# A four-layer recurrent and attention kernel: gate matmuls split 18 and 18, p ahead of the wait for base, three banks for turned scores

### What is the reference?

```python
x = x + attention0(x, cond)        # 16 heads of 8 channels over 256 positions, masked softmax
x = x + gru(cond, x)               # 128 time steps, state (8, 256)
x = x + rk4(cond, cond, x)         # 128 time steps, state q and p (8, 256)
x = x + attention3(x, cond)        # one head, repeated 16 times, masked softmax

def cell(h, x):                    # gru
    gi = x @ W_ih + b_ih
    gh = h @ W_hh + b_hh
    r = sigmoid(i_r + h_r); z = sigmoid(i_z + h_z)
    n = tanh(i_n + r * h_n)
    return (1 - z) * n + z * h

def derivative(q, p, drive):       # rk4 evaluates this four times a step
    dq = q - q**3 / 3 - p + drive + tanh(q) @ coupling.T + bias
    dp = 0.08 * (q + 0.7 - 0.8 * p)
    return dq, dp
# q, p = clip(q + DT/6*(dq1+2*dq2+2*dq3+dq4), -20, 20), and p alike
```

### What was edited?

In the recurrence (substep 2 changes as substep 1 does) the gate product is cut after three column blocks instead of four: 18 matmuls stand behind coupling 4 and 18 behind coupling 1 (before: 24 and 12). On VectorE the next p, which reads u and not base, waits for u by a semaphore of its own and is issued ahead of the wait for base. In substep 4 the second part of h is made behind the cubic and the third part of tanh, no longer ahead of them. In attention 0 the turned scores get three PSUM banks in place of two, and the products with V share one bank (two halves) in place of two. ScalarE's table for sigmoid is loaded ahead of the 12 evictions of the GRU's input product, no longer behind them.

```diff
-GRU_CUT = 4
+GRU_CUT = 3
...
-        s_bank, st_bank, ys_bank, turn_bank = bank[0:3], bank[3:5], bank[5:7], bank[7]
+        s_bank, st_bank, ys_bank, turn_bank = bank[0:3], bank[3:6], bank[6], bank[7]
...
         def y_bank(r):
-            return ys_bank[r % 2][:, D * (r // 2 % 2):D * (r // 2 % 2) + D]
+            return ys_bank[:, D * (r % 2):D * (r % 2) + D]
...
-                nc.scalar.activation(pt_of[n // GROUP % 2][:, n % GROUP, :], st_bank[n % 2], ACT.Exp).then_inc(pt_ready, 1)
+                nc.scalar.activation(pt_of[n // GROUP % 2][:, n % GROUP, :], st_bank[n % 3], ACT.Exp).then_inc(pt_ready, 1)
...
+            act.preload_act_table_set("sigmoid_and_others")
             act.wait_ge(prep_ready, 1)
             for m in range(2 * JT):
...
-            act.preload_act_table_set("sigmoid_and_others")
...
-            nc.vector.scalar_tensor_tensor(u[:], p[:], -BETA, q[:], ALU.mult, ALU.add)
+            nc.vector.scalar_tensor_tensor(u[:], p[:], -BETA, q[:], ALU.mult, ALU.add).then_inc(u_ready, 1)
...
             dve_base(dve, STEP[0])
+            dve.wait_ge(u_ready, n)
+            dve_next_p(dve, STEP[0], pv[0], pv[1]).then_inc(p_ready, 1)
             dve.wait_ge(base_ready, n)
-            dve_next_p(dve, STEP[0], pv[0], pv[1]).then_inc(p_ready, 1)
             dve.wait_ge(couple_ready, n)
             dve_next_q(dve, STEP[0], qe[1])
...
-            dve.wait_ge(base_ready, n)
+            dve.wait_ge(u_ready, n)
             dve_next_p(dve, STEP[2], pv[0], pv[3]).then_inc(p_ready, 1)
             dve.wait_ge(p_diff_ready, i + 1)
             nc.vector.scalar_tensor_tensor(p_sum[:], pv[2][:], 2.0, p_diff[:], ALU.mult, ALU.add).then_inc(p_sum_ready, 1)
+            dve.wait_ge(base_ready, n)
             dve.wait_ge(couple_ready, n)
             dve_next_q(dve, STEP[2], qe[3])
...
-            if more2:
-                dve_h_rest(dve, i + 2)
             dve_t_rest(dve, n)
             dve_cub(dve, n, qe[3])
             dve_t_part3(dve, n)
+            if more2:
+                dve_h_rest(dve, i + 2)
             dve_lin(dve, STEP[3], pv[3], lin_q4).then_inc(lin_ready, 1)
             dve.wait_ge(p_third_ready, i + 1)
             if more2:
+                dve.wait_ge(h_rest_ready, i + 3)
                 dve_h_part3(dve)
             dve.wait_ge(lin_ready, i + 1)
             dve_base(dve, STEP[3])
+            dve.wait_ge(u_ready, n)
+            dve_next_p(dve, STEP[3], p_third, p_raw).then_inc(p_raw_ready, 1)
             dve.wait_ge(base_ready, n)
-            dve_next_p(dve, STEP[3], p_third, p_raw).then_inc(p_raw_ready, 1)
             dve.wait_ge(couple_ready, n)
             dve_next_q(dve, STEP[3], q_raw)
...
-                if n >= 2:
-                    pe.wait_ge(pt_ready, n - 1)
+                if n >= 3:
+                    pe.wait_ge(pt_ready, n - 2)
...
-                if r >= 2:
-                    pe.wait_ge(y_copied, r - 1)
+                if r >= 1:
+                    pe.wait_ge(y_copied, r)
```

More of the change, by code:

```diff
@@ L215, in build @@
         gi_mm, gi_ready = sem("gi_mm"), sem("gi_ready")
+        u_ready = sem("u_ready")
         h_rest_ready, h_part3_ready, gh_ready, gi_slot_ready, gsum_ready = (
@@ L722, in dve_rk @@
                 dve_gru_sum(dve, i + 1)
+            dve.wait_ge(u_ready, n)
+            dve_next_p(dve, STEP[1], pv[0], pv[2]).then_inc(p_ready, 1)
             dve.wait_ge(base_ready, n)
-            dve_next_p(dve, STEP[1], pv[0], pv[2]).then_inc(p_ready, 1)
             dve.wait_ge(couple_ready, n)
@@ L850, in _ @@
             dve.wait_ge(xs_ready, B // 2)
-            nc.vector.memset(psum[:, 5:7, :], 0.0).then_inc(y_cleared, 1)
+            nc.vector.memset(psum[:, 6:7, :], 0.0).then_inc(y_cleared, 1)
             def row_max(m):
@@ L1047, in scores_t_wait @@
                     pe.wait_ge(vs_ready, 4)
-                if n >= 2:
-                    pe.wait_ge(pt_ready, n - 1)
+                if n >= 3:
+                    pe.wait_ge(pt_ready, n - 2)
             def scores_t_half(n, t):
                 b, at, hp = place(n)
-                mm = nc.tensor.matmul(st_bank[n % 2][:, D * t:D * t + D], ks[at:at + ROWS, hp, b, P * t:P * t + P],
+                mm = nc.tensor.matmul(st_bank[n % 3][:, D * t:D * t + D], ks[at:at + ROWS, hp, b, P * t:P * t + P],
                                       qs[at:at + ROWS, hp, b, :], start=True, stop=True)
```

### Where does the old version spend its time?

The page is one execution under the profiler, slowest core; times in us unless marked ns, Lnnn a source line. Parts: engine busy times, 40 slices in busy tenths (PEclk is TensorE's granted clock), DMA queues, the critical chain, the costliest instruction groups (busy, mean ns, idle before and its releaser), DMA issues.

```text
span 975.0 us, 48752 instructions
## 1 busy us (share of the span) xinstructions
PE 741.2 (76%) x18376; PEld 597.1 (61%) x18376; DVE 799.9 (82%) x5679; ACT 427.7 (44%) x2049; POOL 466.4 (48%) x2213
## 2 busy tenths in 40 slices
PE   4577777877777777777777777777777777777797
PEld 1322323346767677767677777777777777777574
DVE  5667766019999999999999999999999999999466
ACT  2346666344444444444444444444444444444321
POOL 6422222026565656565656565655565656565100
PEclk9779999585555555555555555555555555555799
DMA  8233100000000000000000000000000000000000
GB/s 227 81 100 96 46 4 5 1 1 3 5 4 5 4 4 4 4 4 4 3 5 4 4 4 4 4 5 3 5 4 4 4 4 4 5 4 4 1 17 28
DMA packets 9955, 17.59 MB, mean 18 GB/s; under 512 B 3450, under 2 KB 6328, under 8 KB 9592
## 3 DMA queue, kind: packets, MB, share of 16 engines
q1 hardware_dynamic: 8456, 13.03, 4.8%
q10 hardware_dynamic: 1264, 1.44, 0.4%
HBM read 4.62 MB, written 1.26 MB: 6 GB/s over the span
## 4 chain that ended last, share of the span: by engine, by line
DVE 63%; PE 14%; ACT 13%; issue 6%; SPq 2%; DMA 2%; ACTq 1%; POOL 0%; POOLq 0%; DVEq 0%
DVE tst L666 8%; DVE tst L670 7%; DVE cub L675 6%; DVE base L683 5%; ACT tst L500 5%; DVE u L661 4%; DVE p L686 4%; PE psum L1068 4%; DVE gsum L655 4%; ACT rz L482 3%; PE psum L1131 2%; DVE q L689 2%; DVE p_raw L686 2%; DVE lin_dp L696 2%; ACT pt L571 2%
## 5 line engine op out<-in xcount | busy, mean ns | idle before, releaser
L958 PE MATMUL psum<-tst,cpl_parts 128*128 128x8 bf16 x12288 | 412.6, 169 | 155.7 <-ACT tst L500 155.4
L958 PEld LDWEIGHTS psum<-tst,cpl_parts 128*128 128x128 bf16 x12288 | 371.3, 105 | 188.9 <-ACT tst L500 188.0
L942 PE MATMUL psum<-hst,whh_parts 128*128 128x24 bf16 (+2 forms) x4608 | 159.1, 174 | 7.1 <-DVE hst L651 2.7
L942 PEld LDWEIGHTS psum<-hst,whh_parts 128*128 128x128 bf16 x4608 | 143.6, 104 | 15.2 <-issue 6.0
L500 ACT ACTIVATE tst<-q 128x16 f32<-128x16 f32 x256 | 55.5, 217 | 176.4 <-DVE q L689 176.4
L666 DVE TENSOR_TENSOR tst<-tst 128x16 f32<-128x16 f32 x512 | 94.1, 184 | 29.2 <-ACT tst L500 19.7
L859 DVE TENSOR_REDUCE mx<-psum 128x2 f32<-128x512 f32 x128 | 85.4, 687 | 32.5 <-PE psum L1035 31.2
L670 DVE TENSOR_TENSOR tst<-tst 128x16 f32<-128x16 f32 x512 | 100.2, 196 | 0.0
L683 DVE SCALAR_TENSOR_TENSOR base<-cub,lin 128x16 f32<-128x16 f32 x512 | 86.1, 168 | 0.2
L503 ACT ACTIVATE sq<-q 128x16 f32<-128x16 f32 x384 | 78.6, 205 | 0.0
L360 POOL TENSOR_TENSOR lin_qd<-drive_half,q 128x16 f32<-128x16 f32 x128 | 28.5, 223 | 98.9 <-DVE q L773 98.5
(11 more groups left out here) (175 smaller groups left out, 1531.5 us busy)
## 6 DMA issues: line engine op xcount, KB each, us to landing
qs<-q_parts SPq DMA_DIRECT2D x48, 64.0 KB, 2.0
ks<-k_parts SPq DMA_DIRECT2D x48, 64.0 KB, 2.0
mask<-in_cond ACTq DMA_DIRECT2D x1, 1024.0 KB, 5.3
xn<-in_x SPq DMA_DIRECT2D x1, 1024.0 KB, 7.7
qs<-fill SPq DMA_DIRECT2D x2, 512.0 KB, 8.5
ks<-fill SPq DMA_DIRECT2D x2, 512.0 KB, 11.3
result<-qs SPq DMA_DIRECT2D x8, 128.0 KB, 1.7
whh<-in_L_cond_W_hh SPq DMA_DIRECT2D x1, 768.0 KB
```

The costliest lines, as they stand in the source:

```text
L942: mm = nc.tensor.matmul(gh_ps[:, j, 0:g, :], whh_parts[:, w, k, P * j:P * j + P], h_up[:, 0:g, k, :], start=(w == 0 and k == 0), stop=(w = ...
L958: mm = nc.tensor.matmul(couple_ps[:, o, :], cpl_parts[:, w, k, P * o:P * o + P], t_up[:, g, k, :], start=(g == 0 and w == 0 and k == 0), s ...
```

### How long did it take before?

| | us |
|---|---|
| median of 3 runs | 969.0 (968.47 to 976.77) |
| profiled execution | 976.91, its span 975.0 |
| stretch 60 to 225 us (attention 0 for the most part) | 165: PE busy 126.91, DVE 87.68, ACT 91.55; granted clock 0.87 |
| stretch 245 to 930 us (recurrence for the most part) | 685: PE busy 530.28, DVE 628.40, ACT 296.92, POOL 391.63; granted clock 0.51 |

### Faster or slower?

New time over old: 1.0267, so slower.

The changed kernel takes 1000.7 us (median of 4 runs, 998.91 to 1006.68) beside 970.75 us for the kernel before: a ratio of 1.0267 with a 95% interval of 1.0225 to 1.0309, slower by about 26 us. The forecast was 948 us. Beside the experiments the kernel before took 974.77 us (median; the first four experiments) and 973.98 us (the last two), and their ratios are to those runs.

A forecast was written before the change was run, and what follows sets the result against it. The prediction took the coupling product of 24 matmuls to release each new q in the recurrence, VectorE being nearly full. It summed 969 - 16 (recurrence) - 4 (attention) - 1 (table load) = 948 us, range 938 to 960.

The forecast's parts named there:

- TensorE is free earlier, so the first coupling and its q come 0.10 us earlier: First substep: with 18 gate matmuls instead of 24, the coupling waits for tanh alone, 0.10 us less a step.
- Without the wait for base q_raw follows the coupling by 0.04 us, and elsewhere q stays where it is: Fourth substep: no wait for base and the h remainder later, so q_raw follows the coupling by 0.04 us; 0.05 us less.
- Substeps two and three gain nothing: Recurrence: these substeps already end with the coupling, so the change gives them no gain.
- The second part of h behind the third part of tanh helps: Fourth substep: moving the h remainder there, together with dropping the wait for base, gives 0.05 us less.
- The ceiling of 0.15 us a step: Recurrence: the most the first and fourth substeps could save, 0.15 us x 128 = 19 us.
- Attention, 4 us from a third bank: Attention: a third bank removes part of TensorE's 8.5 us wait before turned scores; turns of y still wait for ScalarE.
- The table load, 1 us: ScalarE's earlier table load hides about 1 us.
- the 16 us forecast for the recurrence: 128 recurrent steps: 16 us taken of a 19 us ceiling, since the larger gate part is tight.
- gate matmuls that overrun the second tanh: Strongest way to be slower: 18 gate matmuls overrun by 0.15 us a step, 985 us; slower by over 1% had chance 0.03.

The follow-up runs named there:

- the first four experiments: Second wait added to the kernel before, 999.35 us; in the changed kernel, waits swapped, 972.9 us, or p behind base, 975.12 us; split alone in the kernel before, 964.85 us.
- the last two: Kernel before with split and late second part of h, 973.73 us; changed kernel with waits swapped and second part of h at its old place, 962.78 us.

### Why was the prediction wrong?

The main cause of the slower time (ratio 1.0267) is a second wait directly ahead of each q. The loop of a substep is q, tanh, coupling product, q; VectorE starts q when the coupling is done. Before, q stood behind the wait for the coupling alone, since the wait for base stood ahead of p, and it started 0.04 us after the coupling's last matmul (0.09 us in the fourth substep). The change issues p early and leaves the wait for base just ahead of the wait for the coupling. One of the two then is an instruction of VectorE's sequencer: in these kernels the one written second, here that for the coupling, which is met last; q is handed on only after it, 0.11 us behind the coupling. With nothing but that second wait added to the kernel before, a wait already met, the kernel took 999.35 us (ratio 1.0271, 1.0235 to 1.0307) beside 1000.7 us for the whole change (1.0267). With the two waits only swapped in the changed kernel it took 972.9 us (0.9999): 0.21 us a step, 27 us in all, hung on the order of two lines. The other parts of the change in the recurrence are smaller and add up with it. Taken in this order: a step took 5.412 us before; the split of the gate product took off 0.087, the late second part of h put on 0.063, the early p with the coupling's wait written first 0.000, and the order of the two waits 0.212, which makes the 5.600 us of the changed kernel.

The Trainium skill, "Perfetto Trace Analysis", section "Identifying Dependency Chains", says that an instruction which waits on several engines may have semaphore instructions inserted ahead of it with the further conditions. The trace agrees: 128 DVEq entries of 0.02 us stand at the line of the coupling's wait, in the chain with 0.04 us of issue behind them. The same page, section "Per-engine timelines", has an engine instruction wait in a queue behind the sequencer, already decoded, whereas a sequencer's instruction holds the next one back until it is done. The gaps agree: 0.04 us from the coupling's end to q where q carries that wait itself, 0.11 us where the sequencer does.

Point by point:

- **TensorE is free earlier, so the first coupling and its q come 0.10 us earlier.** Right in mechanism, too large in size. With the split 18 and 18 alone the coupling started 0.27 us behind tanh instead of 0.37, but its matmuls took 0.03 us longer, so the first substep fell by 0.066 us; the fourth fell by 0.023 us, which was not foreseen. The kernel took 964.85 us (0.9897, 0.9857 to 0.9937), 11 us less over the 128 steps. The 18 matmuls behind the first coupling fitted ahead of the second tanh: that substep stayed at 1.330 us.
- **Without the wait for base q_raw follows the coupling by 0.04 us, and elsewhere q stays where it is.** This is the step that failed. The wait was not taken away; in all four substeps it was moved from p to q, and its cost there was put at nothing: the prediction counted only when each semaphore is reached and took a met wait for free. In the changed kernel q came 0.11 us after the coupling in the first three substeps instead of 0.04, and 0.12 us instead of 0.09 in the fourth.
- **Substeps two and three gain nothing.** They gained nothing, and lost 0.071 and 0.077 us by that gap, which is 19 us over 128 steps, the larger part of the 24 us that the recurrence grew by. In the first substep the later q took back more than the coupling, which started 0.07 us earlier, had gained: it grew by 0.03 us.
- **The second part of h behind the third part of tanh helps.** Wrong in sign. Moved on top of the split, it raised the fourth substep from 1.376 to 1.444 us and the kernel to 973.73 us (0.999, 0.9961 to 1.0019), which takes back most of the split's gain. The third part of h got a second wait with the move and started 0.11 us after the second part had ended, and base and q wait behind it. In the changed kernel this bounds the fourth substep: base ended at 510.53 us and the last q of the step started at 510.56, so the early p gained nothing there.
- **The ceiling of 0.15 us a step.** With the waits swapped and the second part of h at its old place the step fell by 0.125 us, 16 us in all; the kernel took 962.78 us (0.989, 0.9838 to 0.9941). That is the 16 us forecast for the recurrence, in part by luck: the first substep gave 0.06 us instead of 0.10, the fourth 0.065 instead of 0.05. The reading of the loop was sound; what it left out was the price of waiting.
- **Attention, 4 us from a third bank.** The traces give no sign of 4 us. TensorE's waits in 65 to 185 us (total us, times, longest), first before, then after:

```profile
PE psum L1053 <- ACT xn L571: 8.5, 15, 1.9
PE psum L1092 <- ACT x L577: 4.0, 10, 0.4
```

```profile
PE psum L1098 <- ACT x L578: 17.2, 13, 2.8
```

The wait of the turned scores for the exponential is gone from the list, but the turn of y waits for its copy on ScalarE 17.2 us instead of 4.0. The same holds in all eight traces: 8.4 to 11.7 us and 3.7 to 4.5 us with the old banks, not listed and 15.7 to 17.7 us with the new ones. TensorE comes sooner to the next place where it waits for ScalarE. The input product of the next layer starts at 187.3 us in both kernels. Where the granted clock from 65 to 185 us was alike, the last turn of y ended at 182.9 us with the old banks (clock 1.00) and 180.8 with the new (0.99), and at 0.94 at 186.9 with the old and 186.1 and 188.0 with the new. By these pairs the banks are worth about 2 us at most, and perhaps nothing; they were not run alone.

- **The table load, 1 us.** Right. From the start of the last input matmul to the first q_raw are 12.3 us before and 11.5 us after; the load of 1.28 us no longer stands in that stretch. The four traces with the late load have 12.3 to 12.4 us, three of the four with the early one 11.2 to 11.4, the changed kernel 11.5.

The way to be slower that the prediction named, gate matmuls that overrun the second tanh, was not what happened: the second substep kept its length with the split alone.

### What carries over to other kernels?

In a loop of small instructions, count the waits ahead of the instruction that closes the loop: in this kernel a second one, even one long met, cost 0.07 us each time when it made the late wait an instruction of the sequencer. Keep the late semaphore as the one that the instruction itself carries; here that was the wait written first. Or leave the early one with an instruction ahead; before the change p carried the wait for base, and q started 0.04 us after the coupling. When a wait is to be removed, check where its line went. The profile shows it as a DVEq line at the late wait in the chain, and as more instructions in all at the same number of arithmetic ones.

### What did the runs show of the hardware that was not expected?

- A wait already met is free or not by its place. Added to the kernel before, ahead of the coupling's wait, it cost 0.19 us a step, 24 us for 512 of them, in a kernel whose engines did the same work; in the changed kernel with the coupling's wait written first it cost nothing that shows: 5.388 us a step and 972.9 us, beside 5.388 us and 975.12 us with p behind the wait for base and one wait ahead of q.
- Two successive waits are not equal: written in one order q stands 0.11 us behind the coupling, in the other 0.04 us. It holds for whichever is late: in the fourth substep of the kernel with swapped waits base was the late one and had the instruction of its own, and q came 0.10 us after base.
- The split pays also at the other end of TensorE's queue: the fourth substep became 0.023 us shorter, since h was ready 0.05 us earlier behind tanh, VectorE came sooner to the second part of tanh, and the coupling product took 0.80 us instead of 0.83. Why h was ready earlier was not traced.
